# Second attention: causal masks added by VectorE, and narrow score tiles of two heads in one PSUM bank

### What is the reference?

```python
k_enh = k + kv_gate * gram_gate * k_geo
v_enh = v + kv_gate * gram_gate * v_geo
scores = jnp.einsum('bhtd,bhsd->bhts', q, k_enh) * SCALE
scores = jnp.where((diffs >= 0)[None, None], scores, -jnp.inf)
attn = jax.nn.softmax(scores, axis=-1)
out = jnp.einsum('bhts,bhsd->bhtd', attn, v_enh)
```

### What was edited?

The mask matmul is gone. For a tile on the diagonal VectorE runs one `tensor_tensor_reduce`, which adds a float32 mask `later` from SBUF, writes the sum back to PSUM and takes the row minimum; tiles off the diagonal keep `tensor_reduce`. `later` is 512 columns wide, zero but for its last 128, which hold the window mask; the two bf16 constants go. Tiles with at most 256 valid columns ("small") lie two to a bank, in its halves, with one signal when both are filled and one when both are read. In a small step the four heads' score matmuls are issued in one run ahead of `values`.

```diff
--- before.py
+++ after.py
@@ -690,7 +690,7 @@
                     split_queries(g + 2)
 
 
-def attention_b(nc, name, QS4, KS4, V9, O_all, ident, hmask, ones_r, ident_bf, later_bf, cols):
+def attention_b(nc, name, QS4, KS4, V9, O_all, ident, hmask, ones_r, later, cols):
 
     NG = B_HEADS // GRP
     HALF = BANK // P
@@ -737,15 +737,25 @@
         k = n - 2
         return k if 0 <= k < STEPS and ends_chunk(k) else None
 
-    slot = {}
+    def s_part(m):
+
+        qt, c = S_STEPS[m % PER]
+        return qt, c, min(BANK, P * (qt + 1) - c * BANK)
+
+    def is_small(m):
+
+        return s_part(m)[2] <= BANK // 2
+
+    slot, opened = {}, 0
     for n in range(-LAG, STEPS + 3):
         if n + LAG < STEPS:
             for a in range(GRP):
-                slot["s", n + LAG, a] = len(slot)
-        if turns_max(n) is not None:
-            slot["max", turns_max(n)] = len(slot)
-        if turns_out(n) is not None:
-            slot["out", turns_out(n)] = len(slot)
+                slot["s", n + LAG, a] = opened
+                opened += a % 2 or not is_small(n + LAG)
+        for kind, k in (("max", turns_max(n)), ("out", turns_out(n))):
+            if k is not None:
+                slot[kind, k] = opened
+                opened += 1
 
     with Phase(nc, name) as ph:
         st = ph.psum("st", [P, GRP, BANK])
@@ -766,11 +776,6 @@
         pv_done, out_ready, inverted = ph.sem("pv_done"), ph.sem("out_ready"), ph.sem("inverted")
         block = ph.block()
 
-        def s_part(m):
-
-            qt, c = S_STEPS[m % PER]
-            return qt, c, min(BANK, P * (qt + 1) - c * BANK)
-
         def t_part(n):
 
             c, kt = T_STEPS[n % PER]
@@ -800,14 +805,13 @@
                 j = tile_of(m)
                 if a == 0 and c == 0:
                     pe.wait_ge(q_alone, j + 1)
-                s = open_slot(slot["s", m, a])
-                diag = qt // HALF == c
-                at = b * SEQ + c * BANK
+                second = is_small(m) and a % 2 == 1
+                s = bank[slot["s", m, a] % SLOTS_S] if second else open_slot(slot["s", m, a])
+                at, to = b * SEQ + c * BANK, second * (BANK // 2)
                 wide = max(w, 2 * P)
-                ins = nc.tensor.matmul(s[:, 0:wide], alone[j % RING][:, a, :], KS4[:, g, at:at + wide], start=True, stop=not diag)
-                if diag:
-                    ins = nc.tensor.matmul(s[:, w - P:w], ident_bf[:, :], later_bf[:, :], start=False, stop=True)
-                ins.then_inc(slot_filled, 1)
+                ins = nc.tensor.matmul(s[:, to:to + wide], alone[j % RING][:, a, :], KS4[:, g, at:at + wide], start=True, stop=True)
+                if second or not is_small(m):
+                    ins.then_inc(slot_filled, 1)
 
             def scores_t(n, pair):
 
@@ -864,14 +868,15 @@
                     scores_t(n, 1)
                     shifts_t(n, 0)
                     shifts_t(n, 1)
+                together = GRP if ahead and is_small(m) else GRP // 2
                 if ahead:
-                    scores(m, 0)
-                    scores(m, 1)
+                    for a in range(together):
+                        scores(m, a)
                 if 0 <= n - 1 < STEPS:
                     values(n - 1)
                 if ahead:
-                    scores(m, 2)
-                    scores(m, 3)
+                    for a in range(together, GRP):
+                        scores(m, a)
                 if turns_max(n) is not None:
                     k = turns_max(n)
                     pe.wait_ge(max_ready, halves_before[k] + 1)
@@ -888,8 +893,16 @@
                 qt, c, w = s_part(m)
                 u = slot["s", m, a]
                 dve.wait_ge(slot_filled, u + 1)
-                nc.vector.tensor_reduce(least[m // PER % 2][:, c, a, qt:qt + 1], bank[u % SLOTS_S][:, 0:w], AX.X, ALU.min
-                                        ).then_inc(slot_free, 1)
+                second = is_small(m) and a % 2 == 1
+                to = second * (BANK // 2)
+                s, found = bank[u % SLOTS_S][:, to:to + w], least[m // PER % 2][:, c, a, qt:qt + 1]
+                if qt // HALF == c:
+                    ins = nc.vector.tensor_tensor_reduce(out=s, in0=s, in1=later[:, BANK - w:], scale=1.0, scalar=3e38,
+                                                         op0=ALU.add, op1=ALU.min, accum_out=found)
+                    if second or not is_small(m):
+                        ins.then_inc(slot_free, 1)
+                else:
+                    nc.vector.tensor_reduce(found, s, AX.X, ALU.min).then_inc(slot_free, 1)
 
             def finish_max(m):
 
@@ -1866,7 +1879,7 @@
         with ExitStack() as a:
             gate_b = a.enter_context(nc.sbuf_tensor("gate_b", [P, TILES, B_HEADS], F32))
             ones_r = a.enter_context(nc.sbuf_tensor("ones_r", [P, P], F32R))
-            ident_bf, later_bf = (a.enter_context(nc.sbuf_tensor(n, [P, P], BF16)) for n in ("ident_bf", "later_bf"))
+            later = a.enter_context(nc.sbuf_tensor("later", [P, BANK], F32))
             cols = [a.enter_context(nc.sbuf_tensor(f"cols{i}", [P, QT, P], F32)) for i in range(2)]
 
             QS4 = a.enter_context(nc.sbuf_tensor("QS4", [P, B_HEADS // GRP, TOK], F32R))
@@ -1874,8 +1887,8 @@
             def constants():
 
                 nc.gpsimd.tensor_copy(ones_r[:, :], col["ones"])
-                nc.gpsimd.tensor_copy(ident_bf[:, :], ident[:, :])
-                nc.gpsimd.tensor_copy(later_bf[:, :], col["window"])
+                nc.gpsimd.memset(later[:, 0:BANK - P], 0.0)
+                nc.gpsimd.tensor_copy(later[:, BANK - P:], col["window"])
                 for c in cols:
                     nc.gpsimd.memset(c[:, :, :], 0.0)
 
@@ -1885,7 +1898,7 @@
             V9 = a.enter_context(nc.sbuf_tensor("V9", [P, TILES, B_HEADS, 32], F32))
             prepare_b(nc, xnT, w_kv, kv_bias, gate_b, KS4, V9, ident)
             O = a.enter_context(nc.sbuf_tensor("Ob", [P, TILES, D], F32))
-            attention_b(nc, "attn_b", QS4, KS4, V9, O, ident, col["hmask"], ones_r, ident_bf, later_bf, cols)
+            attention_b(nc, "attn_b", QS4, KS4, V9, O, ident, col["hmask"], ones_r, later, cols)
             project_out(nc, "out_b", O, 1, wob, boutb, X, ident)
         moe("moe2", 1)
         with Phase(nc, "store") as ph:
```

### What does the profiler show before the change?

One profiled execution on the slowest core, in us unless ns is written; L12 is line 12 of the kernel. 1 busy time (PEld: TensorE's weight loads), 2 busy tenths in 40 slices (PEclk: granted clock), 3 DMA queues, 4 the chain that ended last, 5 costly groups with the idle time before them and its releaser, 6 DMA issues. The chain is left out here.

```text
span 1184.4 us, 18918 instructions
## 1 busy us (share of the span) xinstructions
PE 1006.3 (85%) x6474; PEld 651.5 (55%) x6474; DVE 761.2 (64%) x2007; ACT 598.5 (51%) x1179; POOL 328.1 (28%) x418
## 2 busy tenths in 40 slices
PE   4589999999989999999739367789999999997483
PEld 2457666676667666676439234355544445544372
DVE  5177766767567756777533599777777777763522
ACT  2477666666567666766213254314555555555120
POOL 0422112211122112210053206443443333421522
PEclk9799999999999999999959689878999999998587
DMA  5630000000000000000151100000000000000613
GB/s 176 150 88 1 1 1 1 1 2 1 1 1 1 1 1 1 1 1 1 40 175 46 46 0 1 1 1 1 1 2 1 1 2 1 1 1 3 192 56 90
DMA packets 47615, 32.40 MB, mean 27 GB/s; under 512 B 9104, under 2 KB 43680, under 8 KB 47520
## 3 DMA queue, kind: packets, MB, share of 16 engines
q1 hardware_dynamic: 45472, 26.93, 8.0%
q0 software_dynamic: 2048, 4.26, 1.1%
HBM read 21.59 MB, written 11.69 MB: 28 GB/s over the span
## 5 line engine op out<-in xcount | busy, mean ns | idle before, releaser
L891 DVE TENSOR_REDUCE attn_b_least<-attn_b_slot 128x1 f32<-128x512 f32 (+3 forms) x384 | 195.0, 552 | 64.5 <-PE attn_b_slot L809 43.8
L622 ACT ACTIVATE attn_a_prob<-attn_a_score,attn_a_m_all 128x128 f32<-128x128 f32 (+7 forms) x256 | 188.8, 740 | 65.5 <-DVE attn_a_m_all L544 62.3
L958 ACT ACTIVATE attn_b_probT<-attn_b_st 128x1024 f32<-128x1024 f32 (+1 forms) x192 | 145.2, 808 | 149.9 <-PE attn_b_st L833 148.5
L540 DVE TENSOR_REDUCE attn_a_m_far<-attn_a_score 128x1 f32<-128x512 f32 (+3 forms) x192 | 105.6, 550 | 71.7 <-PE attn_a_score L451 60.9
L463 PE MATMUL attn_a_slot<-tab,attn_a_prob 128*128 128x128 f32 x1152 | 151.6, 276 | 0.0
L807 PE MATMUL attn_b_slot<-KS,attn_b_alone 128*128 128x512 f32 (+2 forms) x384 | 147.4, 454 | 3.2 <-POOL attn_b_alone L980 2.4
L475 PE MATMUL attn_a_o<-attn_a_ptsb,Vd 128*64 128x512 f32 x288 | 142.3, 613 | 0.0
L475 PE MATMUL attn_a_o<-attn_a_ptsa,Vd 128*64 128x512 f32 x288 | 142.2, 612 | 0.0
L463 PEld LDWEIGHTS attn_a_slot<-tab,attn_a_prob 128*128 128x128 f32 x1152 | 134.3, 142 | 10.7 <-issue 3.2
L807 PEld LDWEIGHTS attn_b_slot<-KS,attn_b_alone 128*128 128x128 f32 x384 | 74.8, 205 | 86.1 <-DVE attn_b_least L891 52.5
L631 ACT ACTIVATE attn_a_ptsa<-attn_a_slot 128x512 f32<-128x512 f32 x144 | 85.7, 595 | 69.8 <-PE attn_a_slot L463 69.3
(11 more groups left out here) (223 smaller groups left out, 1857.3 us busy)
## 6 DMA issues: line engine op xcount, KB each, us to landing
moe_weights_w<-in_L_ffn_w_dram SPq DMA_DIRECT2D x32, 256.0 KB, 5.0
to_experts<-xn SPq DMA_DIRECT2D x2, 1056.0 KB, 9.0
moe_experts_xe<-to_experts SPq DMA_DIRECT2D x16, 132.0 KB, 2.6
bias_by_query_and_key<-bias_by_distance SPq DMA_DIRECT2D x2, 1024.0 KB
bias_near<-bias_by_query_and_key SPq DMA_DIRECT2D x2, 1024.0 KB, 8.1
from_experts<-xn SPq DMA_DIRECT2D x2, 1024.0 KB, 9.6
moe_experts_back<-from_experts SPq DMA_DIRECT2D x8, 256.0 KB, 3.8
moe_weights_b<-in_L_ffn_b_dram SPq DMA_DIRECT2D x16, 64.0 KB, 5.4
```

The costliest lines, as they stand in the source:

```text
L540: nc.vector.tensor_reduce(least, score[t % 2][:, at:at + nk - win], AX.X, ALU.min).then_inc(far_done, 1)
L622: nc.scalar.activation(probs(g)[:, j, 0:nk], score[t % 2][:, at:at + nk], ACT.Exp, bias=m_all[:, j:j + 1], scale=-1.0, accum_out=rowsum[g ...
L891: nc.vector.tensor_reduce(least[m // PER % 2][:, c, a, qt:qt + 1], bank[u % SLOTS_S][:, 0:w], AX.X, ALU.min).then_inc(slot_free, 1)
L958: nc.scalar.activation(probT[n % 2][:, two, lo:], st[:, two, lo:], ACT.Exp, scale=-1.0).then_inc(exp_done, 1)
```

### How fast was the old version?

| | |
|---|---|
| time, median of 3 (lowest to highest) | 1184.18 us (1183.88 to 1186.83) |
| the profiled execution: its time, span | 1186.11 us, 1184.4 us |
| busy over the span: PE / DVE / ACT / POOL | 1006.3 / 761.2 / 598.5 / 328.1 us |
| attention B, 778 to 1083 us: PE / DVE / ACT / POOL busy of 305 us | 299.3 / 220.0 / 153.4 / 115.8 us |
| mask matmuls (L809) | 256, 230 ns each |
| row minima (L891) | 384, 195.0 us busy, 552 ns each |

### Did it help?

Faster: a run takes 1.4% less time than it did.

The changed kernel takes 1166.47 us (median of 4, 1165.98 to 1167.63) against 1184.03 us (median of 4, 1181.58 to 1186.83): 17.6 us less, ratio 0.9857, 95% interval 0.9831 to 0.9882.

The account below looks back on a forecast made before the run. TensorE was taken to bound attention B, afterwards still but by little. From 1184.18 us, 27 us for masks, less a third for waits and 1 us for the first ten steps, left 17: 1167 us, between 1155 and 1180.

Parts of the forecast that it names:

- TensorE set the pace of the kernel before: Steady stretch of attention B: TensorE busy for all 237 us, VectorE for 182.5 us (77%), its reductions mostly waiting for score matmuls.
- a mask costs 0.105 us, 27 us for all: TensorE, attention B: a 512-column score pair takes 0.87 us with masks, 0.66 without; 256 mask matmuls save 27 us.
- a third of it is lost to waits for VectorE: Wide diagonal steps, three banks: new waits for VectorE take a third of the 27 us off again.
- the fused operation costs VectorE little: VectorE, attention B: 0.03 to 0.08 us extra for each of 256 tiles, 8 to 20 us in all, accumulator read hidden.
- two heads in a bank merely ease the waits: Narrow steps: two heads in a bank ease the waits for VectorE; no size of its own was given.
- 1 off for the first ten steps: First ten steps, where only scores run: 1 us more taken off the gain.
- The strongest case against: Accumulator read not hidden: 0.22 us more per masked tile, 46 us in the steady stretch, about 1190 us; slower overall: 0.09.

### Why was the prediction right?

The main cause is that TensorE paced attention B and the change took 256 mask matmuls off it. A group is four heads of one batch, twelve steps of the stage, and there are eight. With nothing changed but the masks left out, a group falls from 35.50 to 33.50 us, 16 us for the eight groups; the whole change brings it to 33.13, 19.0 us for eight, and the kernel from 1184.03 to 1166.47 us. I had said 1167, within 1155 to 1180.

*That TensorE set the pace of the kernel before: right.* TensorE was busy for all of the steady stretch and VectorE idle for 23% of it. With VectorE's row minima reading only half of their columns, masks still on TensorE, the group took 35.49 us, as before, while taking the masks off TensorE shortened it by 2.00.

*That a mask costs 0.105 us, 27 us for all: right for the pair, too high for the sum.* A 512-column pair starts the next work after 0.67 us instead of 0.87; a 384-column pair after 0.56 instead of 0.75, a 256-column pair after 0.44 instead of 0.63. That is 0.10 us a mask, 3.1 us for the 32 of a group and 25 us for all, but a group without masks is only 2.00 us shorter. The Trainium skill ("TensorE: Matmul & The Clock Gate", section "Back-to-back issue gap") gives about 81 ns for a pair of weight load and 128-column matmul in a stream; the spacing of 0.10 us here is somewhat above it, and far below the 230 ns that the record of one mask matmul shows.

*That a third of it is lost to waits for VectorE, in the wide steps on the diagonal: the size was roughly right, the place wrong.* 3.1 - 2.00 = 1.1 us a group, 35%, is lost in the kernel without masks, which has no added work on VectorE at all. Halving the columns that VectorE reads there gives back 0.41 us (33.50 to 33.09): that much was VectorE's. Most of what is left stands behind ScalarE's exponentials, in the second-pass scores and shifts: one stretch of them is 1.29 us long that takes 0.91 with the masks, and another 0.89 instead of 0.67, 0.60 us of the 0.7 left; the trace names ScalarE for the first, and for the second the cause is only inferred from when the exponentials end. In the changed kernel the same two stretches take 1.23 and 1.10 us, 0.75 us lost in a group, and a second part, about 0.7, is lost around the bank that holds a transpose: the narrow step there takes 1.85 us, though it took 1.95 in the kernel before with four masks (0.4 us) and without the run of four (0.2 us); and the last two heads before the other transpose of row minima take 0.79 us instead of 0.58. The wide pairs on the diagonal, which I had expected to wait, do not: they take 0.67 us, no more than a pair without a mask. The changed kernel's timeline at the stretch of 1.23 us:

```profile
909.27 0.50 PE L827 MATMUL attn_b_st<-QS,KS 32*128 32x512 f32 x4
...
910.05 1.94 ACT L971 ACTIVATE attn_b_probT<-attn_b_st 128x1024 f32<-128x1024 f32 x2 [1.25 <-PE attn_b_st L837]
...
911.47 1.07 PE L827 MATMUL attn_b_st<-QS,KS 32*128 32x512 f32 x4
...
912.04 0.19 PEld L827 LDWEIGHTS attn_b_st<-QS,KS 32*128 32x128 f32 x2 [0.39 <-ACT attn_b_probT L971]
```

The step from 909.27 to 911.47 is 2.20 us long. ScalarE starts its two exponentials at 910.05 and ends them at 911.99, and only then can the last two score matmuls of the next step go, at 912.04. ScalarE is busy for 58% of the steady stretch, and in this very step it stood idle for 1.25 us before it started: it is not short of time, but the scores of two steps share one tile, and the short step leaves no room for filling it, reading it and filling it again. No run took this wait away, so that its share is read from the timeline, not tried. The idle time of the weight loads is no measure of it: over 200 us in the middle of the stage the loads of these scores stand idle behind ScalarE for 3.4 us in the kernel before, 17.5 in the changed one and 3.5 in the changed one without the run of four, though the stretch is 1.23 us long in both of the last; with packing and the run but the masks on TensorE they stand idle for 11.4 us, and no stretch is longer than before.

*That the fused operation costs VectorE little, 0.03 to 0.08 us a tile: right, near the low end.* Two of them on 512 columns start 0.62 and 0.65 us apart, four plain reductions of 512 columns last 2.48 us together, 0.60 apart: 0.02 to 0.05 us more, and the 0.14 us accumulator read is hidden. VectorE's busy time from the first score matmul to the last output rose by 7.3 us, from 219.3 to 226.5, 28 ns for each of 256 tiles and just under my 8 to 20. The masks moved without the rest gave a group of 34.03 us, 0.53 more than no masks at all: 17 ns a tile in the mean, 4 us in all. It is not spread evenly: 0.40 of the 0.53 us lies in the one narrow step between two transposes (2.37 against 1.97 us). The Trainium skill ("VectorE: DVE Perf Modes", section "The TRN2 errata — SBUF-src ops pay a fixed extra latency per instruction") has 691 ns for a float32 tensor_tensor add of 512 columns, in a section on operands in SBUF. The records here, with one operand and the result in PSUM, last 700 to 730 ns. As far as the two can be compared, adding, writing back and reducing in one pass cost hardly more than adding.

*That two heads in a bank merely ease the waits: right in kind, but I gave it no term, and none to the run of four.* With the masks on VectorE, two heads in a bank are worth 0.53 us a group, nearly all of it in the one narrow step between two transposes, and issuing the four narrow heads in one run is worth 0.37 on top, 7.2 us of the 19.0 for eight groups. The run works on TensorE itself: four narrow heads take 0.66 us in one run and 2 x 0.43 in two. That saves about 0.6 us in three of the four narrow steps, of which 0.2 is lost again in the second-pass scores behind one of them (1.10 us instead of 0.90). With the masks still on TensorE both together gave only 0.46 us.

So the sum came out partly by luck. I had 27 us for the masks, 9 off for waits and 1 off for the first ten steps. Counted by the groups the masks are 25 us with 9 lost to waits even without the fused operation, which costs 4 more; packing and the run, to which I gave nothing, put back 7. Whether the 1 us for the first ten steps is right stays open, since no run isolates them.

The strongest case against, an accumulator read that isn't hidden, did not come about: it overlaps the next operation in every row looked at where work stood ready.

### What carries over to other kernels?

Take a small operation's price from the start-to-start spacing of its neighbours with and without it, not from its record (0.10 us against 230 ns here), and then ask, step by step, which other engine has its work ready inside the shortened step: an engine that is busy 58% on average can still hold up the short steps, when a tile has to pass to it and back within them. Where a fused add and reduction is available, a mask on a pacing TensorE can move to VectorE cheaply: here it cost 0.53 us of the 2.00 us a group that the masks were worth, and packing took about that much off again. Where the stage repeats, compare its period at one clock; it told 0.4 us a group apart, where whole times spread by 10 us.

### What did the runs show of the hardware?

Part of the spread of the whole times seems to come from TensorE's clock at the start of the stage. In both kernels below TensorE has next to nothing to do from 776 to 778 us, and then runs at 0.50 until 784. Rows by stretch from there on (us, PE, PEld, DVE, ACT, POOL, clock, DMA) of the kernel before and of the kernel with masks and half of the columns read:

```profile
785.00:790.00 5.00, 4.21 (x15) 2.18 (x14) 4.93 (x10) 0.00 (x0) 1.37 (x2) 0.84 0.00 0
790.00:795.00 5.00, 4.96 (x17) 3.14 (x15) 4.14 (x10) 0.00 (x0) 1.04 (x1) 0.50 0.02 3
```

```profile
785.00:790.00 5.00, 3.83 (x21) 2.44 (x19) 4.56 (x14) 0.00 (x0) 1.22 (x2) 1.00 0.00 0
790.00:795.00 5.00, 5.00 (x25) 3.29 (x24) 4.73 (x16) 0.00 (x0) 2.09 (x2) 1.00 0.01 3
```

Both come back to the full clock, 2.4 GHz, at about 785. The one then falls to 0.50, 1.2 GHz, and stays there from about 789 to 809 us; the other keeps 2.4 GHz. What decides between them these rows do not show, since TensorE has gaps in both between 786 and 790. From the first score matmul to the first second-pass scores they take 22.8 and 17.5 us, though their groups are equal to 0.01 us. Not all of that is the clock, as VectorE reads less in the second. A kernel whose VectorE reads everything (two heads in a bank and the run of four, masks on TensorE) and which kept 2.4 GHz from about 787 takes 39.3 us from the first score matmul to the first reciprocal, the kernel before 44.4; their groups differ by 0.46 us, so that some 4 to 5 us are left for the clock, an estimate. Among 14 runs of the kernel before the time goes from 1177.21 us at a mean clock of 0.926 to 1187.61 at 0.911; those means are over the whole kernel, and in which stretch the clock differed is not on record.
